# Starting the expert tiles of a mixture-of-experts layer inside the last stages of a graph attention pipeline

### Which function is being tuned?

```python
def gnn(node_features, adjacency_matrix, w_src, w_dst, b):          # 32 graphs, N = H = 256
    scores = leaky_relu(s_src[:, :, None] + s_dst[:, None, :] + b[0], 0.2)
    scores = where(adj + eye == 0, -inf, scores)
    return einsum('bij,bjh->bih', softmax(scores, axis=-1), node_features)

def ffn(x, Wg, bg, W1, b1, W2, b2):                                 # E = 8, K = 2, FF = 1024
    w, idx = top_k(x @ Wg + bg, 2)
    w = softmax(w, axis=-1)
    h = silu(einsum('bsh,ehf->ebsf', x, W1) + b1[:, None, None, :])
    y = einsum('ebsf,efh->ebsh', h, W2) + b2[:, None, None, :]
    comb = einsum('bske,bsk->ebs', one_hot(idx, 8), w)
    return einsum('ebsh,ebs->bsh', y, comb)

x = x + gnn(layernorm(x), adj, ...)
x = x + ffn(layernorm(x), ...)
```

### Which lines change?

A first plan is made in ticks 32 to 34 from the counts of the first 20 graphs. It orders the experts by their counts (the order in which weights are now loaded, into slots), and lists 16 tiles that are full by then. Tiles 0 to 9 are done in ticks 36 to 45, one after each tick of the graph pipeline, on every engine; tiles 10 to 15 follow. A second plan, made in ticks 42 to 45, lists the other 55 tiles, which wait for all scatters as before. There are 71 tiles as before. The hidden layer of tiles 0 to 6 goes through three banks of PSUM instead of four; the hidden values of tiles 0 to 10 use memory of the last weight slot. From tick 38 on, GpSimd issues a graph's four scatters between the output additions of a tile. The diff, cut to its core:

```diff
+EARLY_GRAPHS = 20
+EARLY = 16
+LATE = TILES - EARLY
+assert EARLY * TILE <= 2 * N * EARLY_GRAPHS - E * (TILE - 1)
...
+        h_banks = [b[:, :].rearrange("p (f n) -> p f n", f=2) for b in (bank[0], bank[1], bank[2], small)]
...
-        DRAIN_SPLITS = 3
-        SPLIT_TICKS = [36, 38, 41]
-
...
+        FIRST = 36
+        THREE_BANKS = 7
+        EARLY_HID = 11
+        SPLIT_TICKS = [35, 36]
...
+        STEP_SPLITS = [()] + [(q,) for q in range(2, 2 * E)]
+        assert len(STEP_SPLITS) <= EARLY
...
+        PERM = 8
+        PLAN_A = 30
+        PLAN_B = PLAN_A + 22
+        PLAN_PARTS = {32: 8, 33: 11, 34: 11, 42: 6, 43: 5, 44: 6, 45: 5}
+        assert sum(PLAN_PARTS.values()) == PLAN_B
...
+        def slot_bound(t):
+            per = N * 2 * EARLY_GRAPHS // E
+            s = 1
+            while -(-(s * per - s * (TILE - 1)) // TILE) <= t:
+                s += 1
+            assert s <= E
+            return s - 1
+        def h_group(t, j):
+            if isinstance(t.i, int) and t.i < THREE_BANKS:
+                return h_banks[(4 * t.i + j) % 3]
+            return h_banks[j]
+        def hid_of(t):
+            return (early_hid if isinstance(t.i, int) and t.i < EARLY_HID else hid)[t.slot(2)]
+        def ticks(eng, tick, step):
             for k in range(2 * U):
                 tick(At(U, k // U, k % U))
             with eng.Fori(2, GRAPHS // U) as m:
@@ -327,14 +376,16 @@
                     tick(At(U, m, k))
             for k in range(GRAPHS, STAGES):
                 tick(At(U, k // U, k % U))
-
-
-        SPLIT_STEPS = E + 1
+                if k >= FIRST:
+                    step(At(2, 0, k - FIRST))
+        SPLIT_STEPS = EARLY + 1
         TURNS = (TILES - SPLIT_STEPS) // 2 - 1
         assert SPLIT_STEPS + 2 * TURNS + 2 == TILES
...
+                e = sp.value_load(slot_expert_i[0:1, q // 2:q // 2 + 1], min_val=0, max_val=E - 1)
                 sp.dma_start(stage[q % 2][:, :].rearrange("p (k f) -> p k f", k=KT if q % 2 == 0 else FT),
-                             src[q // 2]).then_inc(w_in[q % 2], 16)
+                             src[bass.ds(e, 1)].rearrange("a p k f -> (a p) k f")).then_inc(w_in[q % 2], 16)
...
-                store_x2(k.back(9))
+                if not isinstance(k.i, int) or k.i < GRAPHS + 1:
+                    store_x2(k.back(9))
+                else:
+                    if k.i == GRAPHS + 1:
+                        sp.wait_ge(plan_steps, PERM)
+                        load_w(0)
+                        load_w(1)
+                        store_x2(k.back(9))
+                        store_x2(k.back(8))
+                    store_x2(k.back(7))
...
+            def pad():
+                sp.wait_ge(plan_steps, PLAN_A + 1)
+                for e in range(E):
+                    end = sp.value_load(region_end[0:1, e:e + 1], min_val=e * REGION, max_val=e * REGION + TOKENS)
+                    sp.dma_start(rows[bass.ds(end, TILE), :].rearrange("(s p) w -> p s w", p=P),
+                                 template[:, :, :]).then_inc(padded, 16)
 
             def step(t):
+                if isinstance(t.i, int) and t.i == 0:
+                    sp.wait_ge(plan_steps, PLAN_A)
+                    for g in range(8):
+                        sp.wait_ge(scatter_done[g], 64 * ((EARLY_GRAPHS - g + 7) // 8))
+                if isinstance(t.i, int) and t.i == EARLY:
+                    sp.wait_ge(plan_steps, PLAN_B)
+                    sp.wait_ge(padded, 16 * (E + 1))
+                    for s in scatter_done:
+                        sp.wait_ge(s, 64 * GRAPHS // 8)
...
+            def mixed(k):
+                return isinstance(k.i, int) and k.i >= FIRST + 2
             def tick(k):
-                scatter(k.back(14))
-                root1(k)
-                free(k.back(15))
-                root2(k.back(6))
-            pool.sem_inc(rows_free, 8)
-            ticks(pool, tick)
-
-            for i, s in enumerate(x2_stored):
-                pool.wait_ge(s, 16 * GRAPHS // 4)
-            pool.wait_ge(trash_zeroed, 16)
+                if mixed(k):
+                    free(k.back(15))
+                else:
+                    scatter(k.back(14))
+                    root1(k)
+                    free(k.back(15))
+                    root2(k.back(6))
 
             def step(t):
                 v = t.back(2)
+                if isinstance(v.i, int) and v.i == 0:
+                    for s in x2_stored:
+                        pool.wait_ge(s, 16 * GRAPHS // 4)
+                    pool.wait_ge(trash_zeroed, 16)
                 if v.within(TILES):
                     pool.wait_ge(yout_ready, 2 * (v.i + 1))
                     pool.wait_ge(tok_copied, v.i + 1)
@@ -566,7 +638,9 @@
                         nc.gpsimd.indirect_dma_start(
...
+                        if isinstance(t.i, int) and t.i < STAGES - FIRST:
+                            g = FIRST + t.i - 14
+                            scatter(At(U, g // U, g % U), (s,))
                         pool.wait_ge(added, 16 * (SUB * v.i + s + 1))
...
+                if q == 8:
+                    for s in (ad_ready, scores_ready, probs_turned, probs_ready, attn_ready, logits_ready):
+                        sc.wait_ge(s, GRAPHS)
+                    sc.wait_ge(x2_steps, 3 * GRAPHS)
+                    sc.wait_ge(stats1_steps, 4 * GRAPHS)
+                    sc.wait_ge(stats2_steps, 4 * GRAPHS)
+                    sc.wait_ge(row_lo_ready, GRAPHS)
                     for s in x2_stored:
                         sc.wait_ge(s, 16 * GRAPHS // 4)
+                if q // 2 == E - 1:
+                    sc.wait_ge(y_ready, EARLY_HID)
...
+                if isinstance(k.i, int) and k.i in PLAN_PARTS:
+                    for _ in range(PLAN_PARTS[k.i]):
+                        next(planning)
...
+            def plan():
+                link(v.tensor_tensor(cnt[:, :], free_at[:, :], origin[:, :], ALU.subtract))
+                yield
+                link(v.scalar_tensor_tensor(out=key[:, :], in0=cnt[:, :], scalar=float(E), in1=expert_no[:, 0:E],
+                                            op0=ALU.mult, op1=ALU.subtract))
+                yield
+                link(v.tensor_tensor(by_slot[:, :, :], over_slots(key[:, :]),
+                                     key[:, :].unsqueeze(2).to_broadcast((P, E, E)), ALU.is_gt))
+                yield
+                link(v.tensor_reduce(order[:, :], by_slot[:, :, :], AX.X, ALU.add))
+                yield
+                link(v.tensor_tensor(slot_is[:, :, :], over_slots(order[:, :]),
+                                     expert_no[:, 0:E].unsqueeze(2).to_broadcast((P, E, E)), ALU.is_equal))
+                yield
...
+                yield from list_tiles(0, EARLY, E)
+                assert n[0] == PLAN_A, n
...
+                yield from list_tiles(EARLY, LATE, E + 1)
+                assert n[0] == PLAN_B, n
+            planning = plan()
...
-            ticks(pe, tick)
 
             def hidden(t):
 
                 if t.within(TILES):
-                    e = pe.value_load(tile_expert[0:1, bass.ds(t.i, 1)], min_val=0, max_val=E - 1)
+                    e = pe.value_load(tile_slot[0:1, bass.ds(t.i, 1)], min_val=0, max_val=E - 1)
                     pe.wait_ge(xT_in[t.slot(2)], 16 * (t.turn(2) + 1))
-                    if isinstance(t.i, int) and t.i < E:
-                        pe.wait_ge(w_lo, 2 * t.i + 1)
+                    if isinstance(t.i, int) and t.i < EARLY:
+                        pe.wait_ge(w_lo, 2 * slot_bound(t.i) + 1)
+                    if isinstance(t.i, int) and t.i == EARLY:
+                        pe.wait_ge(w_lo, 2 * E)
+                    if isinstance(t.i, int) and t.i == 0:
+                        pe.wait_ge(nfT_copied, GRAPHS)
+                        pe.wait_ge(exp_ready, 4 * GRAPHS)
+                        pe.wait_ge(probsT_ready, GRAPHS)
+                    if isinstance(t.i, int) and t.i == THREE_BANKS:
+                        pe.wait_ge(ad_copied, GRAPHS)
+                        pe.wait_ge(logits_copied, GRAPHS)
+                        pe.wait_ge(silu_ready, 4 * t.i)
                     for j in range(4):
-                        if t.past(1):
+                        if isinstance(t.i, int) and t.i < THREE_BANKS:
+                            if 4 * t.i + j >= 3:
+                                pe.wait_ge(silu_ready, 4 * t.i + j - 2)
+                        else:
                             pe.wait_ge(silu_ready, 4 * (t.i - 1) + j + 1)
                         settle(pe, "pe")
                         for f in (2 * j, 2 * j + 1):
...
-            pe.wait_ge(plan_steps, PLAN)
-
             def step(t):
+                if isinstance(t.i, int) and t.i == 0:
+                    pe.wait_ge(plan_steps, PLAN_A)
+                if isinstance(t.i, int) and t.i == EARLY:
+                    pe.wait_ge(plan_steps, PLAN_B)
                 hidden(t)
                 result(t.back(1))
+            ticks(pe, tick, step)
```

(127 more changed lines are left out.)

106 lines of the change are left out of this document (72 added, 34 removed).

### What does the profiler show before the change?

The page is one execution under the profiler, slowest core; times in us unless marked ns, Lnnn a source line. Parts: engine busy times, 40 slices in busy tenths (PEclk is TensorE's granted clock), DMA queues, the critical chain, the costliest instruction groups (busy, mean ns, idle before and its releaser), DMA issues.

```text
span 1106.5 us, 31171 instructions
## 1 busy us (share of the span) xinstructions
PE 987.8 (89%) x8241; PEld 855.4 (77%) x8258; DVE 652.6 (59%) x1788; ACT 508.3 (46%) x1123; POOL 466.0 (42%) x496
## 2 busy tenths in 40 slices
PE   4898998896119989999999999999999999999993
PEld 3777776775108878888888888888888888888883
DVE  4798998986707774554554545545455454554551
ACT  2687776775315653343343433434334344343340
POOL 3336777778851333333333333333333333333332
PEclk9899998997559999999999999999999999999997
DMA  5444555534565853433333333333433433333332
GB/s 188 159 128 126 187 161 169 160 122 154 189 203 154 193 121 45 57 53 50 51 53 48 52 53 43 53 52 48 53 54 45 57 53 43 54 44 55 53 37 26
DMA packets 161604, 100.77 MB, mean 91 GB/s; under 512 B 101840, under 2 KB 155280, under 8 KB 161424
## 3 DMA queue, kind: packets, MB, share of 16 engines
q1 hardware_dynamic: 134960, 64.50, 23.6%
q0 software_dynamic: 26592, 35.67, 18.9%
HBM read 34.95 MB, written 46.57 MB: 74 GB/s over the span
## 4 chain that ended last, share of the span: by engine, by line
PE 68%; DVE 10%; issue 9%; POOL 6%; ACT 3%; DMA 2%; ACTq 1%; DVEq 1%; SPq 0%; POOLq 0%; another core or an unknown queue 0%
PE o_ps L1267 32%; PE bank L1247 28%; POOL expert_rows L538 5%; PE o_ps L1138 3%; PE bank L1152 2%; DVE row_region L1074 1%; PE bank L1164 1%; DMA out_dram<-yout,place_tok 1%; DVE row_region L1072 1%; DVE ysum L1084 1%; PE bank L1198 1%; DVE row_region L869 1%; ACT W L661 1%; DVE stat L761 1%; ACT act L693 1%
## 5 line engine op out<-in xcount | busy, mean ns | idle before, releaser
L1247 PE MATMUL bank<-xT,W 128*128 128x256 f16 x3408 | 386.2, 274 | 43.5 <-DMA xT<-expert_rows 40.9
L1247 PEld LDWEIGHTS bank<-xT,W 128*128 x3408 | 333.9, 98 | 84.7 <-issue 44.4
L1267 PE MATMUL o_ps<-W,row_region 128*128 x3408 | 383.8, 273 | 4.4 <-issue 0.9
L566 POOL DMA_INDIRECT out_dram<-yout,place_tok x142 | 239.4, 1686 | 331.1 <-DMA out_dram<-yout,place_tok 246.2
L1267 PEld LDWEIGHTS o_ps<-W,row_region 128*128 128x128 f16 x3408 | 330.5, 98 | 51.8 <-issue 13.8
L693 ACT ACTIVATE act<-bank,b1T 128x256 f32<-128x256 f32 x568 | 232.3, 470 | 89.7 <-DVE row_region L1074 46.2
L705 ACT ACTIVATE yout<-ysum,place_w 128x256 f32<-128x256 f32 x142 | 64.4, 500 | 364.9 <-DVE ysum L1084 299.7
L1072 DVE CAST row_region<-act 128x512 f16<-128x512 f32 x284 | 122.8, 432 | 164.1 <-ACT act L693 163.3
L1074 DVE TENSOR_TENSOR row_region<-act,row_region 128x512 f16<-128x512 f32 x284 | 196.7, 693 | 9.8
L1084 DVE SCALAR_TENSOR_TENSOR ysum<-o_ps,b_sb 128x512 f32<-128x512 f32 x71 | 49.0, 691 | 181.1 <-PE o_ps L1267 179.8
L538 POOL DMA_INDIRECT expert_rows<-row_region,slot x128 | 137.8, 1077 | 41.4 <-issue 37.1
(11 more groups left out here) (131 smaller groups left out, 727.3 us busy)
## 6 DMA issues: line engine op xcount, KB each, us to landing
stage<-in_L_ffn_W_dram SPq DMA_DIRECT2D x16, 1024.0 KB, 5.8
W<-in_x_dram SPq DMA_DIRECT2D x32, 256.0 KB, 3.0
W<-in_adj_dram SPq DMA_DIRECT2D x32, 256.0 KB, 4.2
out_dram<-W SPq DMA_DIRECT2D x16, 256.0 KB, 3.2
out_dram<-x SPq DMA_DIRECT2D x16, 256.0 KB, 3.2
expert_rows<-template SPq DMA_DIRECT2D x9, 260.0 KB, 2.6
out_dram<-yout,place_tok POOLq DMA_INDIRECT x142, 4.1
expert_rows<-row_region,slot POOLq DMA_INDIRECT x128, 3.7
```

What stands on the lines that cost most here:

```text
L566: nc.gpsimd.indirect_dma_start(out, bass.IndirectOffsetOnAxis(ap=place_tok[v.slot(2)][:, s:s + 1], axis=0), yout[v.slot(2)][:, s, :], None ...
L1247: ins = mm(h_ps[j][:, f % 2, :], W[:, bass.ds(e * (4 * HALF) + at, P)], xT[t.slot(2)][:, k, :], start=(n == 0), stop=(n == 5))
L1267: ins = mm(y_ps[t.slot(2)][:, s, :], src[:, f, s * P:(s + 1) * P], W[:, bass.ds(e * (4 * HALF) + at, H)], start=(n == 0), stop=(n == 3 * F ...
```

### How long did it take before?

| | |
|---|---|
| time, median of three | 1109.71 us |
| profiled execution | 1108.34 us, span 1106.5 us |
| busy: TensorE / VectorE / ScalarE / GpSimd | 987.8 / 652.6 / 508.3 / 466.0 us |
| last graph matmul ends (timeline of TensorE) | 288.11 us |
| first tile matmul starts (chain) | 329.05 us |
| scatter, one indirect store (L538), 128 of them | 1077 ns |
| split of one weight piece: ScalarE L661, VectorE L972 | 1905 ns, 2290 ns |
| hidden values of a tile on VectorE: L1072 x4, L1074 x4, L1084 x1 | 432, 693, 691 ns each |

### What was expected?

The prediction took TensorE to bound the kernel except between the two phases, at 10.85 us a tile. Its terms, -62 - 3 + 7 + 15, gave about -43 us, or 1066 us, with 1048 to 1086 us 8 times in 10.

### Did it help?

Change in run time: -1.6%.

The kernel takes 1092.65 us (median, 1091.18 to 1095.50), against 1109.74 us before in the same comparison: ratio 0.984, 95% interval 0.981 to 0.987. It is faster, by 17 us and not by the 43 us forecast; the range of 1048 to 1086 us missed it. The profiled execution has a span of 1089.3 us against 1106.5 us.

A forecast was written before the change was run, and what follows sets the result against it.

The forecast's parts named there:

- 22 us given back in the early tiles: From tile 0 to tile 10: 7 us of graph matmuls between tiles plus 15 us of stalls.
- Tile 0 starts 62 us earlier: Gap before the tile phase: tile 0 starts behind tick 36, near 267 us instead of 329.05 us.
- the 5 us for the first plan: Ticks 32 to 34: 30 dependent small VectorE instructions, where VectorE is nearly full, were estimated to cost 5 us.
- The clock is spared, 3 us: First tile: TensorE's clock need not fall to half ahead of it, sparing about 3 us.
- Graph matmuls between tiles, 7 us: Early tiles: graph matmuls formerly after 262 us now lie between tiles, giving back about 7 us at full clock.
- Stalls of the mixed steps, 15 us, by VectorE at 12 to 14 us a step: Ten steps mixing tiles and graph stages: VectorE needs 12 to 14 us against TensorE's 10.85; 15 us put on stalls.
- Two additions with their waits, 3.4 us each: GpSimd in the mixed steps: two output additions per tile at 3.4 us each including waits, with four scatters between.

### Why was the prediction wrong?

The direction was right, and so was the source of the gain: the gap ahead of the first tile is filled, and the tiles behind tile 10 cost the same as before. The size was wrong, 17 us where 43 were forecast, and with it the account of what is given back.

The forecast was 65 us gained ahead of and at tile 0 (62 for its start and 3 for the clock), 22 us given back in the early tiles, and nothing at the end. The two profiled executions give 54.3 us gained at the start of tile 0, 31.4 us given back from tile 0 to tile 10, 0.6 us gained behind it, and 6.2 us lost behind TensorE's last matmul. So of the miss of 25.7 us, 7.7 are the late start, 12.4 the early tiles (31.4 against 22 less 3) and 6.2 the end, less 0.6.

**Main cause.** The early tiles run while SyncE and GpSimd, which issue in order, still have to issue what the old gap had hidden: the last scatters, eight padding stores and the weights. Tile 0 starts 54.3 us earlier, but from tile 0 to tile 10 it takes 138.2 us against 106.7 us before, and 31.4 us are given back; 15.0 us of that are waits of TensorE for a tile's rows, of a kind that the forecast did not have, 12.86 in one gap ahead of tile 10. There SyncE had waited 11.6 us for GpSimd's copy of tokens and had then issued eight padding stores in 10.64 us before it could ask for the rows. With those stores spread over eight tiles the gap was 4.35 us, so the burst made most of it. Interleaving with graph stages is the smaller part of the loss: with the tiles kept out of the last ticks, tiles 0 to 9 still took 128.9 us, and the kernel 1099.3 us. That the other losses of this run come from the same backlog is read from its timelines, not shown by taking the work out.

**Second part, not in the sum at all.** GpSimd adds the halves of each tile's result to the output one after another, each waiting until the last has landed, and a pair takes about as long as a tile's 10.5 us of matmuls. It was nearly even with TensorE at the end before. After the change it starts early, but from tile 2 to tile 7, with four scatters to each pair, a tile takes it 15.6 us where TensorE needs 13.8 on average over the ten. It falls behind and never catches up, and 23.5 us follow TensorE's last matmul where 17.3 did. With half of the additions left out on both sides the change was worth 26 us and not 17 to 18 (the difference of 8 to 9 us is uncertain by 6 to 7). So this part is shown, though not its exact size, and it leaves the larger part of the miss to the start and the early tiles. Moving four scatters per step ahead of the additions cost 11 us. And with the padding stores spread, tile 10 came 8.6 us earlier and TensorE ended at the same 1065.8 us: closing one gap gained nothing. By the Trainium skill, DMA: Bandwidth & Descriptors, section "Two DMAs through the same engine are not ordered", the issuing engine has to wait on the first DMA's semaphore before it issues one that depends on it. The kernel has such a wait behind each addition. Their length is the profile's: 230.5 us ahead of additions and 179.0 us ahead of the copies of tokens, and no run here left out the waits alone.

Step by step:

- "Tile 0 starts 62 us earlier": 54.3 us. The step that failed is the 5 us for the first plan, taken as all that delays the last attention matmuls. These ended at 275.0 us, not 262.2. VectorE's timeline shows the plan's 30 links from 241.3 to 243.2, from 250.8 to 253.5 and from 259.8 to 263.0 us, 7.6 us in all, and the first weight split from 265.9 to 270.1 us with its wait for ScalarE, now ahead of the last attention and not behind it. The last eight attention matmuls themselves took 3.77 us where they had taken 1.90.
- "The clock is spared, 3 us": hardly. TensorE had small gaps in the last ticks already, and the granted clock was 0.68 from 246 to 275 us, against 0.79 before the change, and 0.50 in the last attention. Tile 0's hidden layer lost 0.8 us (6.23 us against 5.40 at full clock) where the first two hidden layers had lost 2.7 (13.30 against 10.64), but the last attention had already lost 1.9 us, and stretches behind waits ran slow again (12 matmuls in 2.48 us where they take 1.48).
- "Graph matmuls between tiles, 7 us": 5 to 6 us.
- "Stalls of the mixed steps, 15 us, by VectorE at 12 to 14 us a step": the steps came to 13.8 us, but not by VectorE, which was busy 95.5 of 138 us. The waits are 15.0 us for rows and 9.6 us for the silu. Only those for the silu are of the forecast kind (at tile 4 ScalarE had waited 8.5 us for VectorE's sum of the tile before), and they fall only in tiles that use three banks, which the forecast did not count. The 15 us were not worked out either: ten steps of 12 to 14 us against 10.85 give 11.5 to 31.5. That the step length came out is luck.
- "Two additions with their waits, 3.4 us each": too low. This took the wait for a tile's first addition and left out that for the second, which the page books on the copy of tokens (182.1 us). A pair costs GpSimd at least 9.6 us and not 6.8; with four scatters of 1.08 us it comes to 13.9 us a step, as much as VectorE was given, and it measured 15.6. So GpSimd was wrongly held for the lighter engine, and its line was not followed to the end of the kernel. That left out 6.2 us.

What stays open: how much of the 31.4 us each queue would give back alone, and how much of the silu waits four banks would. Spreading the stores and halving the additions together shortened TensorE's part by 7 us (783.9 against 791.0 us), and new waits of about 3 us each for rows and for a weight split took the place of the old one.

### What carries over to other kernels?

A gap in the busiest engine can be where other queues work off their backlog, as it was here; before filling it, list what SyncE and GpSimd issue in it, and in which order they would issue it with the new work between. Follow the second-longest chain to the end of the kernel too: one whose cycle is as long as the bottleneck's, as GpSimd's was here, can keep the delay it starts with. Count its cost from every row on which its waits are booked, not from its own row alone. When a gap is closed and the end does not move, look for the chain that took it back before closing the next.

### What did the runs show of the hardware?

- Eight stores of 260 KB, each with its address from a register, held SyncE's queue for 10.64 us, 1.3 us each (9.09 us before the change, 9.47 with halved additions), though the DMA instruction itself took 0.37 us; the issue of a 1 MB weight load took 0.38 us.
- An indirect addition, whose median to landing was 4.1 us over the kernel before, took 4.9 us (median) and up to 9.1 us from 300 to 413 us after the change, with scatters issued behind it and other traffic beside it. With the scatters ahead of it the median was 3.9 us, the maximum still 8.8 us, so the long ones are not owed to the scatters alone.
- The DMA share was 0.72 over the 138 us of the early tiles, and the scatters took 6.4 us to land from 300 to 410 us, against 3.7 us before the change over the whole kernel.
- After TensorE's wait of 12.86 us ahead of tile 10 the granted clock was 0.78 from 413 to 420 us, and 48 matmuls took 6.92 us in place of 5.40; from 420 us on it was 1.00.
